# Two banks for the first norms, attention filler cut into pure matmul slots, modulation weights loaded one stage earlier

**Profile.** How to read it: one execution, slowest core, us unless ns; L and a number is a source line. 1 busy time by engine, 2 the same in 40 slices (tenths; PEclk the granted TensorE clock), 3 DMA queues, 4 the chain that set the end, 5 groups by cost and what they waited for, 6 DMA issues and landing times.

```text
span 2635.7 us, 43284 instructions; the slowest of 8 cores (2620.7 to 2635.7 us)
## 1 busy us (share of the span) xinstructions
PE 2386.6 (91%) x17364; PEld 1333.9 (51%) x17364; DVE 686.0 (26%) x1215; ACT 1440.5 (55%) x1567; POOL 318.1 (12%) x278
## 2 busy tenths in 40 slices
PE   2568999999989989989899996689999999999999
PEld 1233566666656555656566663234444444444444
DVE  2443212121222222111336666621020110201101
ACT  2442788888978878878788874551302113031120
POOL 1111000000000000000025543422010100101000
PEclk9789999999999999999999997789999999999999
DMA  9413011110111100000436666691120101202001
GB/s 214 151 43 48 5 21 25 25 21 9 25 21 25 21 9 8 6 9 5 73 80 160 139 153 164 187 188 72 49 80 17 64 33 48 71 17 73 33 32 41
DMA packets 119539, 162.74 MB, mean 62 GB/s; under 512 B 37728, under 2 KB 86956, under 8 KB 118320
## 3 DMA queue, kind: packets, MB, share of 16 engines
q1 hardware_dynamic: 80528, 123.80, 15.0%
q0 software_dynamic: 38672, 35.65, 9.9%
q10 hardware_dynamic: 144, 0.52, 0.1%
HBM read 145.27 MB, written 50.34 MB: 74 GB/s over the span
## 4 chain that ended last, share of the span: by engine, by line
PE 83%; DMA 6%; DVE 5%; issue 3%; ACT 1%; SPq 0%; DVEq 0%; POOL 0%; ACTq 0%; POOLq 0%
PE bk L192 43%; PE sc L192 40%; DMA aoR<-ao_scr 3%; DMA wm<-wmod 1%; DMA wms<-wmod 1%; DVE bst L688 1%; ACT h2T L199 1%; DVE bst L296 1%; DVE bst L298 1%; PE bk L196 1%; DMA x_scr<-xo 1%; SPq L64 0%; DMA xr<-x 0%; DVE rec L544 0%; DVE ao_ch L203 0%
## 5 line engine op out<-in xcount | busy, mean ns | idle before, releaser
L199 ACT ACTIVATE expT<-sc,Bneg 128x1024 bf16<-128x1024 f32 x1024 | 1095.8, 1117 | 232.0 <-PE sc L192 213.5
L192 PEld LDWEIGHTS bk<-v_aug,expT 128*128 128x128 bf16 x8192 | 553.2, 99 | 242.8 <-issue 28.7
L192 PE MATMUL bk<-v_aug,expT 128*128 128x129 bf16 x8192 | 646.0, 223 | 3.2 <-DVE rec L544 1.5
L192 PE MATMUL sc<-qS,kS 128*128 128x512 bf16 x2048 | 619.3, 384 | 1.2
L199 ACT ACTIVATE g<-sc,vecT 128x512 bf16<-128x512 f32 x256 | 175.8, 687 | 650.3 <-PE sc L192 650.3
L192 PE MATMUL sc<-h2F,w_sb 128*128 128x512 bf16 x2048 | 444.3, 380 | 0.0
L192 PEld LDWEIGHTS sc<-h2F,w_sb 128*128 128x128 bf16 x2048 | 200.6, 98 | 242.1 <-issue 1.3
L192 PE MATMUL bk<-hT,Wre 128*128 128x512 bf16 x768 | 250.8, 390 | 16.2 <-DVE kS L207 6.1
L192 PE MATMUL bk<-w2lo,g 128*128 128x512 bf16 x768 | 173.6, 379 | 0.0
L192 PE MATMUL bk<-w2hi,g 128*128 128x512 bf16 x768 | 173.6, 379 | 0.0
L192 PEld LDWEIGHTS sc<-qS,kS 128*128 128x128 bf16 x2048 | 156.0, 99 | 24.1 <-issue 12.2
(11 more groups left out here) (140 smaller groups left out, 1573.6 us busy)
## 6 DMA issues: line engine op xcount, KB each, us to landing
xr<-x SPq DMA_DIRECT2D x32, 512.0 KB, 7.1
xo<-x SPq DMA_DIRECT2D x32, 512.0 KB, 4.2
x_scr<-xo SPq DMA_DIRECT2D x32, 512.0 KB, 5.3
x1f<-x_scr SPq DMA_DIRECT2D x32, 512.0 KB, 4.4
out<-x1f SPq DMA_DIRECT2D x32, 512.0 KB, 3.6
ao_scr<-ao_ch SPq DMA_DIRECT2D x32, 256.0 KB, 2.5
wms<-wmod POOLq DMA_DIRECT2D x8, 1024.0 KB, 8.4
w_sb<-w POOLq DMA_DIRECT2D x16, 512.0 KB, 8.5
```

The costliest lines, as they stand in the source:

```text
L192: return p.op("tensor", lambda e: e.matmul(out, lhsT, rhs, start=start, stop=stop, skip_group_check=True), waits, sig)
L199: return p.op("scalar", lambda e: e.activation(out, in_, fn, bias=bias, scale=scale), waits, sig)
```

**Timings so far.**

| what | before |
|---|---|
| time, median of 3 | 2637.83 us (2632.26 to 2638.3) |
| the profiled execution's own time | 2637.31 us |
| its span, slowest core | 2635.7 us (cores: 2620.7 to 2635.7) |
| mean granted TensorE clock, slowest core | 0.958 of full speed |
| busy PE / ACT / DVE / POOL | 2386.6 / 1440.5 / 686.0 / 318.1 us |
| first and last exp of attention start | 269.8 and 1590.5 us |
| PE waiting in 0 to 300 us for the first phase's maxima (DVE nmx L405) | 56.2 us in 8 waits |
| first and last reciprocal of a query chunk's end start (96 of them, 3 a chunk) | 309.4 and 1593.8 us |

**Task.**

```python
mod = (silu(c) @ wmod).reshape(B, 6, 1, -1)            # c (8,1024), wmod (1024,6144)
sa, ca, ga, sb, cb, gb = (mod[:, i] for i in range(6))
ga, gb = (sign(g) * maximum(abs(g), 0.25) for g in (ga, gb))
h = layernorm(x) * (1 + ca) + sa                       # x (8,4096,1024) float32
# attention: 8 heads of 128, a softmax for each head, values of two half-sets of heads
q, k, v = h @ Wq + bq, h @ Wk + bk, h @ Wv + bv
attn = softmax(q @ k.T / sqrt(128))
out = attn @ v1 - lam * (attn @ v2)                    # v1, v2: heads 0-3, 4-7, twice each
x = x + ga * ((layernorm(out) * lnw + lnb) * 0.2 @ Wo + bo)
h = layernorm(x) * (1 + cb) + sb
x = x + gb * (gelu(h @ w1 + b1) @ w2 + b2)             # w1 (1024,4096)
```

**Patch.**

- In the first phase the squared-norm matmuls of head h go to bank 6 + h instead of both to bank 6. The transposes use banks 2, 3, 0, 1 instead of 0, 1, 0, 7. The negated mean times the inverse deviation is made by POOL in two operations instead of by DVE in one.
- `bound` is split in two parts. In attention it is done after the first chunk of the projections, not ahead of them.
- The filler tells with each slot whether its bank holds an unfinished group of matmuls (`PURE`). Near a chunk's end and start pure slots are held back, and step 2 of the next chunk spends up to 6 of them, ending where they end. The number of slots a step follows a rate for each head instead of a constant.
- The weights of `mod2(j + 1)` are asked for when the matmuls of `mod2(j)` have been issued, and the 12 empty slots behind the request are gone.

```diff
@@ -302,8 +302,9 @@
         mvv = mv[:, :].rearrange("p (i s) -> p i s", s=2)
         k4 = act(rsA[c % 2][:, :], mvv[:, :, 1], AF.Ln, [k3, k_const], bias=eps_c[:, 0:1])
         k5 = act(rsA[c % 2][:, :], rsA[c % 2][:, :], AF.Exp, [k4], scale=-0.5)
-        stat_tok[c] = stt(nmA[c % 2][:, :], mvv[:, :, 0], -1.0, rsA[c % 2][:, :], ALU.mult,
-                          ALU.mult, [k5])
+        k6 = tt(nmA[c % 2][:, :], mvv[:, :, 0], rsA[c % 2][:, :], ALU.mult, [k5], eng="gpsimd")
+        stat_tok[c] = ts(nmA[c % 2][:, :], nmA[c % 2][:, :], -1.0, None, ALU.mult, waits=[k6],
+                         eng="gpsimd")
 
     T_pe = {}
 
@@ -316,7 +317,7 @@
 
     hT_tok = {}
     k_mod1 = [None]
-    TB = (0, 1, 0, 7)
+    TB = (2, 3, 0, 1)
 
     def transpose1(c):
         for kp in range(4):
@@ -333,14 +334,14 @@
                 kt = 2 * kp + k2
                 dst = hT[:, kt * S + c * CW:kt * S + (c + 1) * CW]
                 src = bank_bf(b)[:, k2 * 512:(k2 + 1) * 512]
-                if b == 0:
+                if b % 2 == 0:
                     f = ts(dst, src, caT[:, kt:kt + 1], saT[:, kt:kt + 1], ALU.mult, ALU.add,
                            [k, k_mod1[0]])
                 else:
                     f = act(dst, src, AF.Identity, [k, k_mod1[0]],
                             bias=saT[:, kt:kt + 1], scale=caT[:, kt:kt + 1])
             free[b] = f
-            hT_tok[(c, b != 0)] = f
+            hT_tok[(c, b % 2)] = f
 
     v_tok = {}
     k_wvc = {}
@@ -401,29 +402,29 @@
         for h in range(2):
             for w in range(2):
                 n = 2 * h + w
-                sq_free[n] = k = norm_mm(6, sqA[n], w, [sq_tok[n], free[6]])
-            free[6] = p.op("vector", lambda e, h=h: e.reduce_max(
-                nmx[h][:, c:c + 1], bank(6), axis=AXX), [k])
+                sq_free[n] = k = norm_mm(6 + h, sqA[n], w, [sq_tok[n], free[6 + h]])
+            free[6 + h] = p.op("vector", lambda e, h=h: e.reduce_max(
+                nmx[h][:, c:c + 1], bank(6 + h), axis=AXX), [k])
 
     bneg_tok = {}
 
-    def bound(h, b):
+    bnd_tok = {}
+
+    def bound_a(h):
 
         r = h % 2
         k = p.op("vector", lambda e: e.reduce_max(bnd[r][:, 0:1], nmx[r][:, :], axis=AXX),
                  [p.last("dve")])
         k = ts(bnd[r][:, 1:2], bnd[r][:, 0:1], 1e-30, None, ALU.max, waits=[k])
-        yield
-        yield
-        k = act(bnd[r][:, 2:3], bnd[r][:, 1:2], AF.Ln, [k])
-        yield
-        yield
-        k = mm(bank(b)[:, 0:1], p2m7[:, :], bnd[r][:, 2:3], True, True, [k, free[b]], sig=True)
-        yield
-        yield
+        bnd_tok[h] = act(bnd[r][:, 2:3], bnd[r][:, 1:2], AF.Ln, [k])
+
+    def bound_b(h, b):
+
+        r = h % 2
+        k = mm(bank(b)[:, 0:1], p2m7[:, :], bnd[r][:, 2:3], True, True,
+               [bnd_tok[h], free[b]], sig=True)
         k = free[b] = act(bnd[r][:, 3:4], bank(b)[:, 0:1], AF.Exp, [k], bias=nhl_c[:, 0:1])
         bneg_tok[h] = ts(Bneg[:, h:h + 1], bnd[r][:, 3:4], -1.0, None, ALU.mult, waits=[k])
-        yield
 
     wvv = wv_st[:, :].rearrange("p (k n) -> p k n", k=KT)
     Wvd = Wv_d[:, :].rearrange("(k p) n -> p k n", p=128)
@@ -460,18 +461,20 @@
                      Wkqd[i][:, :, 256:H], "wb", [norm_tok[4 * NC - 1], stat_tok[NC - 1]])
     norms1(NC - 1)
     vproj(NC - LAG)
-    gens = [bound(0, 6), bound(1, 7)]
-    for c in range(NC - LAG + 1, NC):
-        for gen in gens:
-            for _ in range(3):
-                next(gen, None)
+    for h in range(2):
+        bound_a(h)
+    vproj(NC - LAG + 1)
+    for h in range(2):
+        bound_b(h, 6 + h)
+    for c in range(NC - LAG + 2, NC):
         vproj(c)
-    for gen in gens:
-        for _ in gen:
-            pass
-
+
+
+    PURE = True
 
     def proj_fill(h, between):
+
+
 
         b = 7
         ks, qs, r = kS[h % 3], qS[h % 3], h % 2
@@ -483,18 +486,20 @@
                     for _ in range(n):
                         k = proj_mm(b, w, h, c, kt, [free[b], k_wb] if kt == 0 else ())
                         kt += 1
-                    yield
+                    if kt < KT:
+                        yield PURE
                 free[b] = ts(dst[:, cs], bank(b), vecT[:, col + h:col + h + 1], None, ALU.add,
                              waits=[k])
                 kq_tok[h] = free[b]
-                tt(sqF[w][:, :], dst[:, cs], dst[:, cs], ALU.mult, [free[b], sq_free[w]])
+                sq_tok[w] = tt(sqF[w][:, :], dst[:, cs], dst[:, cs], ALU.mult,
+                               [free[b], sq_free[w]])
                 yield
                 yield
             for w in range(2):
-                sq_free[w] = k = norm_mm(b, sqF[w], w, [p.last("dve"), free[b]])
-            yield
+                sq_free[w] = k = norm_mm(b, sqF[w], w, [sq_tok[w], free[b]])
             free[b] = p.op("vector", lambda e, c=c: e.reduce_max(
                 nmx[r][:, c:c + 1], bank(b), axis=AXX), [k])
+            yield
             yield
             if c in between:
                 yield from between[c]
@@ -562,19 +567,22 @@
     sc_tok = [None]
     k_sr = [None]
 
-    def mod2(j):
-
-        b = 7
+    k_wms = {}
+
+    def mod2_load(j):
         col = (3 * H, 4 * H, 2 * H, 5 * H)[j // 2] + (j % 2) * 512
+        k_wms[j] = p.dma("gpsimd", wms[:, :].rearrange("p (k n) -> p k n", k=KT),
+                         wmod_d[:, col:col + 512].rearrange("(k p) n -> p k n", p=128), "wm0",
+                         [p.last("pe")])
         if j == 0:
             k_sr[0] = cp(silu_r[:, :].rearrange("p (k n) -> p k n", k=KT),
                          silu_T[:, :].unsqueeze(2).to_broadcast([128, KT, 128]),
                          [k_silu, p.last("pe")])
-        kw = p.dma("gpsimd", wms[:, :].rearrange("p (k n) -> p k n", k=KT),
-                   wmod_d[:, col:col + 512].rearrange("(k p) n -> p k n", p=128), "wm0",
-                   [p.last("pe")])
-        for _ in range(12):
-            yield
+
+    def mod2(j):
+
+        b = 7
+        kw = k_wms[j]
         if j < 4:
             for i in range(4):
                 for kt in range(KT):
@@ -582,8 +590,9 @@
                            wms[:, kt * 512 + i * 128:kt * 512 + (i + 1) * 128],
                            silu_T[:, kt:kt + 1], kt == 0, kt == KT - 1,
                            [free[b], kw] if kt == 0 else (), sig=kt == KT - 1)
-                    if kt % 4 == 3:
-                        yield
+                    if kt % 4 == 3 and (i, kt) != (3, KT - 1):
+                        yield PURE
+            mod2_load(j + 1)
             if j < 2:
                 free[b] = cp(sbT[:, 4 * j:4 * j + 4], bank(b)[:, 0:4], [k])
             else:
@@ -595,7 +604,10 @@
             k = mm(bank(b), silu_r[:, kt * 128:(kt + 1) * 128], wms[:, kt * 512:(kt + 1) * 512],
                    kt == 0, kt == KT - 1, [free[b], kw, k_sr[0]] if kt == 0 else (),
                    sig=kt == KT - 1)
-            yield
+            if kt < KT - 1:
+                yield PURE
+        if j < 7:
+            mod2_load(j + 1)
         old = g_tok.get(j - 1)
         k0 = ts(tg[0][:, :], bank(b), 0.0, 2.0, ALU.is_ge, ALU.mult, [k, old])
         k1 = free[b] = cp(tg[1][:, :], bank(b))
@@ -822,13 +834,24 @@
               w1_d[:, :].rearrange("(k p) f -> p k f", p=128)[:, :, cs],
               "w1%d" % (n // 4), [w1_pe[0]])
 
+    def part_b(h):
+        bound_a(h)
+        yield
+        yield
+        bound_b(h, 7)
+        yield
+        yield
+
     def head_fill(h):
+        between = {3: mod2(2 * h), 7: mod2(2 * h + 1)} if h < 4 else {}
         if h >= 1:
-            yield from bound(h + 1, 7)
-        yield from proj_fill(h + 2, {3: mod2(2 * h), 7: mod2(2 * h + 1)} if h < 4 else {})
+            between[0] = part_b(h + 1)
+        if h == 0:
+            mod2_load(0)
+        yield from proj_fill(h + 2, between)
 
     def prep67():
-        yield from bound(7, 7)
+        yield from part_b(7)
         yield from wo_prep()
 
     IN_ATT = ("gpsimd", ("gpsimd", "gpsimd"), "vector", "vector", "vector")
@@ -851,6 +874,8 @@
         yield
 
     fill = iter(())
+
+    rate = [(8 * 18 + (4 if h else 0) + (21 if h < 4 else 0)) / 125 for h in range(6)]
     for g in range(NG + 2):
         m, pos = g // NT, g % NT
         seg = m - 24
@@ -862,10 +887,16 @@
                     pass
                 fill = head_fill(m // NQC) if seg < 0 else prep67()
                 w1_pe[0] = p.last("pe")
-        if seg < 2:
-            n = 6 if pos == 2 else 1
-            if m < 16 and g % 4 == 3:
-                n += 1
+                acc, tag = 0.0, None
+        if seg < 0:
+            acc += rate[m // NQC]
+            n = int(acc)
+            if pos == 2 and tag:
+                n = 6
+            elif (pos < 2 or pos >= NT - 2) and tag:
+                n = 0
+        elif seg < 2:
+            n = 4 if pos == 2 else 1
         else:
             n = 2 if pos == 2 else 1 if 2 < pos < 31 else 0
             if seg == 2 and pos == 2:
@@ -882,8 +913,12 @@
```

(8 more changed lines are left out.)

**Estimate beforehand.** TensorE was taken to bound both stages, through waits for other engines and the lower clock behind some; 15 us in the first phase and 55 in attention, 70 off 2637.8, gave about 2570 us, range 2540 to 2612.

**Outcome.** Run time went down by 1.7%.

The changed kernel took 2590.08 and 2591.38 us in two timed executions, against 2637.06 us for the kernel before (median of 4): a ratio of 0.9826, 95% interval 0.9809 to 0.9843, or some 46 us less. Two further ones, in which a die ran at a lower clock, are left out. The profiled execution spans 2588.5 us on its slowest core, where the mean granted clock is 0.976 (0.958 before).

The account below looks back on a forecast made before the run.

Parts of the forecast that it names:

- Weights asked for a stage earlier: Attention: asking for weights earlier, with filler drained evenly, should wholly remove the waits for weights.
- Pure slots held back for the change of chunk: Attention: pure slots should remove half of the waits for the chunk's evacuation and the squares.
- The sum for attention: Attention: removed waits and the clock they give back together bring 55 us.
- with the clock that they give back I count 55 us: Attention: removed waits plus the recovered clock, 0.73 behind a wait against 1.00 undisturbed, make 55 us.
- the waits named: Attention: TensorE's waits for weights, for the chunk's evacuation and for the squares, 33.5 us before the change.
- The bound of 1.11 us a step: Attention: an undisturbed 30 us stretch holds 27 exps, 1.11 us a step, with TensorE full.
- The first phase: First phase: a second bank removes 56.2 us of waits, most returns behind ScalarE's evacuation; 2 us a chunk, 15 us gained.
- a little: First phase: the negated mean on GpSimd costs a little of the gain; no size given.
- the way to a slower kernel: Whole kernel: first phase gains nothing and bursts make new waits, then about 2648 us; slower given 0.04.
- the first half: First phase: ScalarE's order and the slower negated mean hold TensorE as long as the bank did, so no gain.
- The second half: Attention: bursts after each chunk change make waits as long as those removed, each with a dip of the clock.

**Why the prediction was right in its direction and its range, and which of its terms were too large.**

The forecast was 2570 us with a range of 2540 to 2612; the kernel took 2590.08 and 2591.38 us, 46 us less than before where about 70 were forecast. By the median of the cores, heads 4 and 5 of attention brought 23.7 us, heads 0 to 3 brought 14.0 and the first phase 7.2.

**The main cause.** The kernel before pushed six filler slots into one step, the third of every query chunk, whatever they held. Where they held a projection's evacuation, square and norm, these stood on VectorE behind the reciprocals and products of the finished chunk; TensorE waited up to 2.99 and 0.95 us in a row with the new chunk's v products behind it, and then worked for some us at half its clock. Heads 4 and 5, which have nothing to do with the modulation, went from 333.0 to 309.3 us; spreading those extra slots over later steps, in the kernel before and with nothing else changed, gave 311.3 us there. Waits of TensorE in these two heads were 21.2 us (the sum of the five entries of the list: 7.1, 6.0, 5.7, 2.2, 0.2) and are 6.5 (1.9, 1.8, 1.7, 1.1), and the mean granted clock rose from 0.95 to 1.00. That is half of the 46 us. The six slots alone are not the cost, but what they hold: with the old schedule put back into the changed kernel, whose projections take 16 slots a chunk instead of 18, heads 4 and 5 still took 310.4 us. Two of their eight changes of chunk then held nothing that waits, the other six one wait of 1.4 to 2.4 us each and never two in a row, 12.3 us with the small ones, and the clock was 0.99.

**Weights asked for a stage earlier: right that the wait goes, too large in what it brings alone.** The 14.3 us of waits for them went wholly, as forecast. With this part alone heads 0 to 3 gained 8.8 us, from 654.9 to 646.1: waits for squares rose from 2.1 to 12.0 us and those for the evacuation of k from 6.1 to 11.3, likely because the filler without its empty slots met the burst in another place. With the old schedule put back into the changed kernel the same heads took 660.8 us, worse than before the change; with the six slots spread in the kernel before, weights still late, they took 662.2. So in these heads the even pace pays only with the early weights, and these pay fully only with it: 640.9 us with both.

**Pure slots held back for the change of chunk: right in kind, but the smaller half.** The forecast gave the pure slots the work of halving the waits at the change. A pure slot is one whose bank holds an unfinished group of matmuls, so that its next matmuls wait for no other engine. Pacing by rate alone, with nothing held back, took 956.7 us from the first exp to the request for the output weights (heads 0 to 5); the changed kernel 950.3, and with the old schedule 971.9. Not pushing the burst brought 15.2 us, holding pure slots back 6.4 us more.

**The sum for attention: 55 us forecast, 37.8 measured (988.1 to 950.3).** The step that failed is "with the clock that they give back I count 55 us". Of these, 23.9 us are waits (14.3 for the weights, half of 19.2 for the chunk's evacuation and the squares), so some 31 us stand for the clock. Each of the two came: the waits named fell from 33.5 to 8.1 us, all waits of heads 0 to 5 from 57.2 us (36.0 in heads 0 to 3 and the 21.2 above) to 18.8, and the lower clock went. By the clock record of the slowest core TensorE had been at half clock for 68.2 us of heads 0 to 5 before, with matmuls running in 60.5 of them; at half speed that is an estimate of 30 us of work. After, there is none. Nor do the two overlap much, since only 7.7 of the 68.2 us lay in idle time.

What failed is to add them and take the sum as time. On the two profiled cores waits and clock together make 69 us, and the stretch shrank by 41 (991 to 950). Most of the rest, 24 of 28 us, went into the same matmuls: they were busy for 931.5 us before, some 901 if the low clock is taken out, and for 925.2 us after at full clock. Short waits can hide in such busy time, because the records of matmuls overlap (two score matmuls are recorded with 0.59 us where the next starts 0.43 us after them). What holds them there stays open. ScalarE, whose exp takes 1.11 us a step, is the likely one: a step without filler matmuls takes 1.00 us in heads 4 and 5 now and took 0.89 before (medians of 99 and 66 steps in the traces). The bound of 1.11 us a step was not reached either: heads 4 and 5 take 309.3 us for 256 steps, 1.21 a step, at a clock of 1.00, and without their 6.5 us of waits it would still be 1.18.

**The first phase: right in the mechanism, half as large.** The second norm bank was forecast to turn most of 56.2 us of waits into others: TensorE does two groups of projections and then waits for ScalarE's evacuation behind the normalization. So it came, and nearly all of it came back: 55.7 us in seven such waits, where the evacuation had held it for 3.5. The forecast gain of 15 us was 7.2 (first exp at 269.0, then 261.8 us). The term that was too small is the negated mean on GpSimd, which was to cost "a little". From the end of ScalarE's second statistics operation to the start of the normalization it was 0.37 us in one chunk before (100.75 to 101.12) and is 1.46 in one now (78.89 to 80.35), on the very chain that holds TensorE; over the eight chunks ScalarE waited 8.2 us for the negated mean where it had waited 3.2. So some 5.0 of the missing 7.8 us went there, an estimate from the two traces; neither the second bank nor the move to GpSimd was run by itself, and the rest stays open. That ScalarE's order is what holds the phase is shown: with the normalization issued behind the first head's evacuations, and nothing else altered in the changed kernel, the first exp came at 224.0 us instead of 261.8, TensorE's waits for the evacuation fell from 55.7 to 18.1 us, and the kernel took 2551.72, 2552.02 and 2573.14 us.

**The clock.** After the waits of 2.99 and 0.95 us two 512-column matmuls took 0.85 us from start to next start, and 0.43 us some 5 us later. The Trainium skill, page "TensorE: Matmul & The Clock Gate", Part 1, gives 426.7 ns a matmul at the lower level and 215.7 ns at the upper for this size; the trace agrees with both. Of the way to a slower kernel that the forecast named, the first half nearly came: ScalarE's order held TensorE in the first phase almost as long as the bank had. The second half, bursts of held-back slots that make new waits with dips of the clock, did not: the clock was 1.00 over heads 0 to 5.

**What to carry to other kernels.**

Work that fills gaps on an in-order engine should be paced, and no fixed burst of it belongs at a place where another engine is busy with a hand-over: what the burst costs depends on what it happens to hold, and any change of the slot count moves that. Waits and low clock that go away are an upper bound of the gain and not the gain: here 69 us of them brought 41. When a wait is taken away by a second buffer, look at what the next wait will be and in which queue its releaser stands; here a change in the order of one queue, on top of the second buffer, brought 37.8 us, where the second buffer with the other edits of that phase had brought 7.2. A small operation moved off a busy engine is not free where its result is on the chain: ScalarE waited 5.0 us more for it here.

**What the runs showed of the hardware that was not expected.**

- Waits in small pieces left the clock up: in the changed kernel with no slots held back TensorE waited 14.9 us in 39 pieces of at most 1.5 us for one operation, and the granted clock was 1.00 over 956 us; in the kernel before 2.99 and 0.95 us with only a norm's two matmuls between them were followed by the lower level. One wait's length did not decide it: in the changed kernel with the old schedule the 6.7 us after a wait of 2.40 us ran at a clock of 1.00, and those after one of 2.39 us at 0.75.
- On GpSimd two operations on 128x4 elements took 0.54 and 0.22 us in the chunk shown, and ScalarE waited 8.2 us for their result over the eight chunks; the one VectorE operation before took 0.16 us, and ScalarE waited 3.2 us.
